# Two common PSUM banks instead of one: the attention output of eight tiles packed into one bank and a spare corner

### Which function is being tuned?

```python
xn = layernorm(x)                               # x: 2 x 1024 x 256
kv_c = xn @ W_kv_down                           # rank 64
q_c = xn @ W_q_down                             # rank 192
# 16 query heads on 4 key/value heads, rotary part of 64, plain part of 128
attn = softmax(causal(q @ k.T * 192 ** -0.5))
att = (attn @ v).reshape(2, 1024, 2048) @ W_o
# feed-forward with int8-valued weights and activations, one scale per tensor / per channel
h = gelu(quant_linear(xn, w1, b1))              # 1024 inner
out = x + att + quant_linear(h, w2, b2)
```

### What was edited?

The output of tile 0 of a head goes to columns 1920 to 1984 of PSUM, in score bank 3, a place that no score uses once tiles 0 and 4 have changed places in their unit; the other seven tiles go to bank 5. Bank 6 becomes a second common bank: from the first user in the loop on, users take bank 6 and 7 in turn, each waiting for the user two before it. Tile 0's products move to the start of slot 5, and its normalising to slot 0 of the step after, where the scores of slot 2 wait for it. The two pairs of output products of a pair of heads change order, and each now waits for its own turned tiles.

```diff
-UNITS = ((7,), (3,), (6,), (5, 1), (2,), (4, 0))
+UNITS = ((7,), (3,), (6,), (5, 1), (2,), (0, 4))
 NS = len(UNITS)
 WIDE = [P * sum(i + 1 for i in unit) for unit in UNITS]
 LAST_OF = [sum(len(unit) for unit in UNITS[:u + 1]) for u in range(NS)]
 
 
-COLS = {7: 0, 3: 4 * CH, 6: 2 * CH, 5: 0, 1: 6 * P, 2: 4 * CH, 4: 2 * CH + P, 0: 2 * CH + 6 * P}
+COLS = {7: 0, 3: 4 * CH, 6: 2 * CH, 5: 0, 1: 6 * P, 2: 4 * CH, 0: 2 * CH, 4: 2 * CH + P}
+FIRST_HEAD = 3 * CH + 3 * P
...
-            usual += [(3, "out", 0), (5, "out", 1)]
+            usual += [(3, "out", 2), (5, "out", 3)]
         if r == 2 and n > REP:
-            usual += [(2, "out", 2), (5, "out", 3)]
+            usual += [(2, "out", 0), (5, "out", 1)]
...
+ONE_BANK = MISC_BASE
+BANK_OF = [7 if i < ONE_BANK or i >= MISC_END else 6 + i % 2 for i in range(MISC_END + 2)]
+USERS_AHEAD = [BANK_OF[:i].count(b) for i, b in enumerate(BANK_OF)]
...
-        head, misc = bank[5:7], bank[7]
+        rest_of_head, first_of_head = bank[5][:, 0:7 * VC], psum[:, FIRST_HEAD:FIRST_HEAD + VC]
+
+        def misc_bank(idx):
+            return bank[BANK_OF[idx]]
...
+        def misc_used(idx):
+            return S["misc6_used" if BANK_OF[idx] == 6 else "misc7_used"]
...
-            def normalise(m, half):
-
-                hb = head[half][:, 0:4 * VC].rearrange("p (t c) -> p t c", c=VC)
-                rc, odd = sm["recip"][:, 4 * half:4 * half + 4], m % 2
+            def normalise(m, first):
+
+                part = first_of_head if first else rest_of_head
+                hb = part.rearrange("p (t c) -> p t c", c=VC)
+                tiles, odd = (slice(0, 1) if first else slice(1, NT)), m % 2
+                rc = sm["recip"][:, tiles]
                 dve.wait_ge(S["pv_done"], NS * (m + 1))
                 dve.reciprocal(rc, hb[:, :, LAT]).then_inc(S["norm_step"], 1)
-                dve.wait_ge(S["norm_step"], 2 * m + (1 if half else 2))
-                if odd == 0 and m >= 2:
+                dve.wait_ge(S["norm_step"], 2 * m + (2 if first else 1))
+                if not first and odd == 0 and m >= 2:
                     dve.wait_ge(S["misc_full"], misc_index(m + 1, "turn", 0) + 1)
-                dve.tensor_tensor(o_norm[:, 4 * half:4 * half + 4, LAT * odd:LAT * odd + LAT], hb[:, :, 0:LAT],
-                                  rc.unsqueeze(2).broadcast_to([P, 4, LAT]), ALU.mult).then_inc(S["head_read"], 1)
-
-            def turn_low(pair, k, nth):
+                dve.tensor_tensor(o_norm[:, tiles, LAT * odd:LAT * odd + LAT], hb[:, :, 0:LAT],
+                                  rc.unsqueeze(2).broadcast_to([P, 1 if first else NT - 1, LAT]), ALU.mult)\
+                   .then_inc(S["head_read"], 1)
...
+            def turn_low(pair, k, nth, idx):
                 dve.wait_ge(S["o_hi_done"], nth)
                 c = slice(k * CH, (k + 1) * CH)
-                dve.tensor_tensor(o_lo[pair][:, c], misc[:, :], o_hi[pair][:, c], ALU.subtract).then_inc(S["misc_used"], 1)
+                dve.tensor_tensor(o_lo[pair][:, c], misc_bank(idx), o_hi[pair][:, c], ALU.subtract).then_inc(misc_used(idx), 1)
...
+                    if n >= 2 and j == 0:
+                        normalise(n - 2, True)
                     if n and j == NS - 1:
-                        normalise(n - 1, 1)
-                        normalise(n - 1, 0)
+                        normalise(n - 1, False)
...
+            def misc_free(idx):
+
+                if USERS_AHEAD[idx]:
+                    pe.wait_ge(misc_used(idx), USERS_AHEAD[idx])
...
-                pe.wait_ge(S["misc_used"], idx)
+                misc_free(idx)
                 w = wq[r]
                 c = slice(b * T + k * CH, b * T + (k + 1) * CH)
-                mm(misc[:, :], w[:, 0, :], qc_hi[:, c], True, False)
-                mm(misc[:, :], w[:, 0, :], qc_lo[:, c], False, False)
-                mm(misc[:, :], w[:, 1, :], qc_hi[:, c], False, False)
-                mm(misc[:, :], w[:, 2, :], qc_rest[:, c], False, False)
-                mm(misc[:, :], w[:, 3, :], qc_rest[:, c], False, True, S["misc_full"])
+                mm(misc_bank(idx), w[:, 0, :], qc_hi[:, c], True, False)
...
+                if u == 2 and n >= 2:
+                    pe.wait_ge(S["head_read"], 2 * (n - 1))
...
+            def values_of(m, u, tile, at):
+
+                o = first_of_head if tile == 0 else rest_of_head[:, (tile - 1) * VC:tile * VC]
+                for j in range(tile + 1):
+                    hi, lo = (pt[u][:, h * WIDE[u] // P + at + j, :] for h in range(2))
+                    v = kv_tok[:, NT * ((m % STEPS) // REP) + j, :]
+                    mm(o, hi, v[:, 0:VC], j == 0, False)
+                    mm(o[:, 0:LAT], hi, v[:, VC:VC + LAT], False, False)
+                    ins = mm(o, lo, v[:, 0:VC], False, j == tile)
+                return ins
+
             def values(m, u):
 
                 if m:
-                    pe.wait_ge(S["head_read"], 2 * m - (1 if u == 0 else 0))
+                    pe.wait_ge(S["head_read"], 2 * m - 1)
                 pe.wait_ge(p_in[u], 32 * (m + 1))
-                b, at = (m % STEPS) // REP, 0
-                for i in UNITS[u]:
-                    o = head[i // 4][:, (i % 4) * VC:(i % 4 + 1) * VC]
-                    for j in range(i + 1):
-                        hi, lo = (pt[u][:, h * WIDE[u] // P + at + j, :] for h in range(2))
-                        v = kv_tok[:, NT * b + j, :]
-                        mm(o, hi, v[:, 0:VC], j == 0, False)
-                        mm(o[:, 0:LAT], hi, v[:, VC:VC + LAT], False, False)
-                        ins = mm(o, lo, v[:, 0:VC], False, j == i)
-                    at += i + 1
-                ins.then_inc(S["pv_done"], 1)
+                at = 0
+                for tile in UNITS[u]:
+                    if tile:
+                        ins = values_of(m, u, tile, at)
+                    at += tile + 1
+                if 0 not in UNITS[u]:
+                    ins.then_inc(S["pv_done"], 1)
+
+            def first_values(m):
+
+                pe.wait_ge(S["lo_done"], min(NS * (m + 1) + 3, NS * LAST))
+                if m:
+                    pe.wait_ge(S["head_read"], 2 * m)
+                values_of(m, NS - 1, 0, 0).then_inc(S["pv_done"], 1)
 
             def turn_pair(k, idx, read):
 
                 pe.wait_ge(S["head_read"], read)
-                pe.wait_ge(S["misc_used"], idx)
+                misc_free(idx)
...
+            def out_tiles(k, entry, idx, turned):
+                pe.wait_ge(misc_used(turned), USERS_AHEAD[turned] + 1)
+                misc_free(idx)
+                out_product(misc_bank(idx), k, entry).then_inc(S["misc_full"], 1)
...
+                    if n and j == NS - 1:
+                        first_values(n - 1)
...
-                            turn_pair(k, idx, 2 * (n - 1))
+                            turn_pair(k, idx, 2 * (n - 1) - k)
                         else:
-                            out_tiles(k, 2 * g + 2 * (s // REP) - 2, idx)
+                            out_tiles(k, 2 * g + 2 * (s // REP) - 2, idx, misc_index(n - n % REP + 1, "turn", k // 2))
...
+                if i == 2:
+                    pe.wait_ge(S["misc6_used"], BANK_OF.count(6))
...
```

More of the change, by code:

```diff
@@ L237, in build @@
             prep_pe prep_act prep_dve prep_pool prep_sp
-            score_done max_done hi_done exp_done lo_done pv_done head_read misc_full misc_used
+            score_done max_done hi_done exp_done lo_done pv_done head_read misc_full misc6_used misc7_used
             rotated pool_step qhi_done qlo_done o_hi_done norm_step
@@ L444, in _, with rotate @@
             HR = ROPE // 2
-            def rotate(n, s, used):
+            def rotate(n, s, idx):
                 raw = q_raw[s % 2]
-                pool.wait_ge(S["misc_used"], used)
+                pool.wait_ge(misc_used(idx), USERS_AHEAD[idx] + 1)
                 pool.tensor_tensor(q_swap[0:HR, :], raw[HR:ROPE, :], sin_sb[HR:ROPE, :], ALU.mult)\
@@ L481, in _ @@
                 if n + 1 < LAST:
-                    rotate(n + 1, n + 1, misc_index(n - 1, "query", 1) + 1 if n else 4)
+                    rotate(n + 1, n + 1, misc_index(n - 1, "query", 1) if n else 3)
                 if n + 1 < LAST:
@@ L596, in query @@
                     act.wait_ge(S["qlo_done"], n - 1)
-                act.activation(q_raw[s % 2][:, k * CH:(k + 1) * CH], misc[:, :], ACT.Copy, scale=SCALE)\
-                   .then_inc(S["misc_used"], 1)
+                act.activation(q_raw[s % 2][:, k * CH:(k + 1) * CH], misc_bank(idx), ACT.Copy, scale=SCALE)\
+                   .then_inc(misc_used(idx), 1)
             def query_high(n, s):
@@ L611, in turned_integers @@
                 if kind == "x":
-                    ins = act.activation(qx_t[:, k % 2, k // 2 * CH:(k // 2 + 1) * CH], misc[:, :], ACT.Copy, bias=-MAGIC)
+                    ins = act.activation(qx_t[:, k % 2, k // 2 * CH:(k // 2 + 1) * CH], misc_bank(idx), ACT.Copy, bias=-MAGIC)
                 elif k < 2:
```

(69 more changed lines are left out.)

### What did one profiled run look like?

How to read it: one execution, slowest core, us unless ns; L and a number is a source line. 1 busy time by engine, 2 the same in 40 slices (tenths; PEclk the granted TensorE clock), 3 DMA queues, 4 the chain that set the end, 5 groups by cost and what they waited for, 6 DMA issues and landing times.

```text
span 769.7 us, 15784 instructions
## 1 busy us (share of the span) xinstructions
PE 646.9 (84%) x6279; PEld 507.0 (66%) x6282; DVE 536.8 (70%) x826; ACT 472.5 (61%) x728; POOL 449.1 (58%) x239
## 2 busy tenths in 40 slices
PE   7897577877798989898989898989888989896857
PEld 5675356655677767766776687668666767675535
DVE  6647367863677777776777676767676867676796
ACT  3463757654666666666667665766676667565553
POOL 2331463956467388738776867676676768640225
PEclk8785679887999999998999999999999999997979
DMA  9565047774697899778878888687888787677103
GB/s 267 194 227 218 9 94 151 144 139 101 140 202 147 140 170 158 133 129 175 165 140 141 148 150 138 136 145 161 143 151 135 144 136 143 119 130 134 25 0 110
DMA packets 326681, 108.35 MB, mean 141 GB/s; under 512 B 308880, under 2 KB 317648, under 8 KB 326480
## 3 DMA queue, kind: packets, MB, share of 16 engines
q1 hardware_dynamic: 325824, 106.75, 70.2%
q10 hardware_dynamic: 784, 0.59, 0.3%
HBM read 21.30 MB, written 10.49 MB: 41 GB/s over the span
## 4 chain that ended last, share of the span: by engine, by line
PE 45%; DVE 24%; ACT 16%; issue 8%; POOL 5%; DMA 2%; POOLq 0%; SPq 0%; ACTq 0%
PE psum L1038 43%; DVE small L848 10%; ACT psum L668 6%; ACT p_src L662 3%; DVE p_src L856 3%; DVE o_lo L874 3%; ACT o_hi L652 2%; DVE hid L1018 1%; DMA pt<-p_src 1%; DVE o_norm L868 1%; DVE small L987 1%; PE psum L1061 1%; DMA acc<-in_L_attn_x 1%; POOL res L504 1%; ACT w_split L624 1%
## 5 line engine op out<-in xcount | busy, mean ns | idle before, releaser
L662 ACT ACTIVATE p_src<-psum,small 128x1024 f16<-128x1024 f32 (+7 forms) x256 | 183.2, 741 | 213.5 <-DVE small L848 213.5
L848 DVE TENSOR_REDUCE small<-psum 128x1 f32<-128x1024 f32 (+7 forms) x256 | 186.8, 750 | 94.3 <-PE psum L1038 94.1
L856 DVE TENSOR_TENSOR p_src<-psum,p_src 128x1024 f16<-128x1024 f32 (+2 forms) x192 | 182.2, 949 | 31.7 <-ACT psum L668 31.7
L1038 PE MATMUL psum<-k_hi,q_hi 128*128 128x512 f32 (+2 forms) x384 | 163.6, 426 | 30.3 <-DVE p_src L856 15.7
L668 ACT ACTIVATE psum<-psum,small 128x1024 f32<-128x1024 f32 (+7 forms) x256 | 177.8, 717 | 0.0
L450 POOL TENSOR_TENSOR q_swap<-q_raw,sin_sb 32x1024 f32<-32x1024 f32 x31 | 74.0, 2388 | 145.0 <-ACT q_raw L597 130.4
L1038 PEld LDWEIGHTS psum<-kv_tok,pt 128*128 128x128 f16 x3456 | 122.3, 101 | 41.4 <-issue 28.1
L1038 PE MATMUL psum<-kv_tok,pt 128*128 128x65 f16 (+1 forms) x3456 | 141.6, 198 | 8.9 <-DMA pt<-p_src 5.0
L1038 PE MATMUL psum<-k_lo,q_hi 128*128 128x512 f32 (+2 forms) x384 | 136.1, 354 | 0.0
L1038 PE MATMUL psum<-k_hi,q_lo 128*128 128x512 f32 (+2 forms) x384 | 136.1, 354 | 0.0
L1038 PEld LDWEIGHTS psum<-k_hi,q_hi 128*128 128x128 f32 x384 | 78.3, 204 | 40.0 <-issue 10.4
(11 more groups left out here) (160 smaller groups left out, 939.7 us busy)
## 6 DMA issues: line engine op xcount, KB each, us to landing
pt<-p_src SPq DMA_TRANSPOSE x384, 3.2
wq_split<-w_split SPq DMA_DIRECT2D x4, 1024.0 KB, 5.8
k_rotated<-k_split SPq DMA_DIRECT2D x8, 512.0 KB, 3.9
wq<-wq_split SPq DMA_DIRECT2D x16, 256.0 KB, 3.2
acc<-in_L_attn_x SPq DMA_DIRECT2D x4, 512.0 KB, 7.6
ffn_t<-in_L_attn_W_o SPq DMA_DIRECT2D x1, 2048.0 KB, 19.6
k_hi<-k_rotated SPq DMA_DIRECT2D x8, 256.0 KB, 3.8
k_lo<-k_rotated SPq DMA_DIRECT2D x8, 256.0 KB, 4.4
```

Source lines behind the costliest of these rows:

```text
L662: ins = act.activation(p_src[u][:, 0, at:at + w], psum[:, COLS[i]:COLS[i] + w], ACT.Exp, bias=nb)
L848: dve.tensor_reduce(sm["mcol"][:, NT * (n % 2) + i:NT * (n % 2) + i + 1], psum[:, COLS[i]:COLS[i] + (i + 1) * P], AX.X, ALU.max, negate=True)\
L856: dve.tensor_tensor(p_src[u][:, 1, :], psum[:, o:o + WIDE[u]], p_src[u][:, 0, :], ALU.subtract)\
L1038: ins = pe.matmul(dst, lhs, rhs, start=start, stop=stop, skip_group_check=True)
```

### What were the times without the change?

| | before |
|---|---|
| median of the runs | 769.91 us |
| profiled execution, time | 771.49 us |
| its span | 769.7 us |
| PE busy | 646.9 us (84%) |
| DVE busy | 536.8 us (70%) |
| ACT busy | 472.5 us (61%) |
| POOL busy | 449.1 us (58%) |
| PE busy in 240 to 390 us / 390 to 540 us | 132.65 / 132.90 of 150 us |
| DVE busy in the same stretches | 109.36 / 108.22 of 150 us |
| granted TensorE clock in the same stretches | 0.97 / 0.99 |

### Faster or slower?

Faster: a run takes 3.7% less time than it did.

The changed kernel took 740.38 us (median of 11 runs, 733.49 to 742.02) where the kernel before took 767.55 us beside it (10 runs): a ratio of 0.9628 (95% interval 0.9594 to 0.9663), 27 us or 3.7% faster. The profiled executions have spans of 738.9 and 769.7 us, 30.8 us apart.

What follows compares the result with a forecast made beforehand. The prediction took PE as the busiest engine, idle mostly for the one common bank: 40 us of waits removed less 15 us given back is 25 us off, so 745 us, range 729 to 763 us.

Steps and rivals of the forecast that it cites:

- The main cause: In the 32 steps, most of PE's idle time comes from the one common bank: waits of 29.1, 6.6 and 5.0 us.
- The term removed: With two common banks in turn, about 40 us of PE's waits for reads that free bank 7 lose their cause.
- The matmuls stay the same: On PE, the change leaves the matmuls as they were; PE was busy 132.65 of 150 us in a middle stretch.
- The term given back: In the steps that turn tiles, 15 us of PE's removed waits return as waits for DVE's subtraction.
- The feared slower end: Tile 0's reciprocal and product on DVE before slot 2's scores add 19 us over 32 steps, to 789 us; slower: chance 0.03.

### Why was the prediction right, and which of its terms were off?

The prediction was 745 us: 40 us of PE's waits for the one common bank removed, 15 us given back as waits for DVE's subtraction, the matmuls unchanged. The kernel took 740.38 us, 27 us less than before.

**The main cause held.** Every product other than scores and outputs went through bank 7 and had to wait for the reader of the one before. From the start of the loop to its end these waits were 57.1 of the 91 us that PE waited in all, and they fell to 6.7 us. With the change kept and all such products put back on one bank the kernel took 763.76 us, 0.4% under the kernel before: the second bank is the gain. The packed output and the moved tile 0 make room for it; whether two banks would gain as much without the new order of the output products was not tried.

**The term removed was larger, and most of it paid in the first steps.** I counted 40 us, the three largest rows of such waits after 120 us. All of them together were 51.0 us there and 57.1 over the loop, and I did not ask in which steps they lie. In steps 0 to 4, where later keys and the integers of the feed-forward also pass through the bank, the waits for it fell from 21.3 to 2.9 us. These five steps gave 24.3 of the 30.8 us between the two profiles, and with two banks only in steps 0 to 8 the kernel already took 742.24 us.

**"The matmuls stay the same" missed their clock.** The count stayed, but PE was busy 18.4 us less in the profiled execution, 11.0 us of it in steps 0 to 4 (with 800 matmuls counted there before and 787 after), where the granted clock rose from 0.85 to 0.96. Not all of that is the bank's: with the rest of the change kept and one bank, the clock there was 0.91 with as many waits as in the kernel before. Between that kernel and the changed one, which run the same 787 matmuls in these steps, PE's busy time fell from 84.97 to 79.47 us, 5.5 of the 21.1 us by which the steps became shorter (111.1 to 90.0). The Trainium skill ("TensorE: Matmul & The Clock Gate", Part 1) says the clock has two levels, 1.2 and 2.4 GHz, and that activity releases the lower one. The rows agree: the three profiled kernels with one bank had 0.85, 0.87 and 0.91 in these steps, the four with two banks 0.93 to 1.00, and in one step of the kernel before the clock was at half, 0.50, right behind two waits for the bank of 2.28 and 3.19 us. That the idle time brings the clock down was read from these stretches and not tried by itself.

**The term given back had the wrong name.** Waits for the subtraction did not grow: 15.7 us before, 12.5 after, over the loop. What grew was PE's wait for transposed exponentials, from 3.2 to 33.3 us, and its wait for the normalising, from 0.8 to 6.0 us. In the steps from 5 to 30 the waits for the bank fell from 35.6 us, most of it the two lines below, to 3.8, and the steps became only 8.4 us shorter.

```profile
PE psum L1038 <- DVE o_lo L874: 27.0, 21, 1.9
...
PE psum L1038 <- ACT q_raw L597: 6.3, 6, 1.1
```

Twelve transposes a step go through one queue; an issue takes 1.27 us at the median whatever the unit, so twelve need 15.2 us of a step of 18.3 (475.7 us for 26 steps), in order, each behind the data it waits for. Before the change it was hardly less, 1.26 us an issue in steps of 18.6:

```profile
L356 SPq DMA_TRANSPOSE pt<-p_src x384: 1180/1258/4290, 93.5 to 711.3; - x192
```

All issues of these steps added up fill 428 of 484 us before and 434 of 476 after. So in the later steps the queue was a limit of nearly the same height as the bank, and taking away either one alone brought little: these 26 steps took 484.1 us before, 475.7 with the second bank, 483.5 with half of the transposes left out and one bank, and 445.3 with both. With the transposes of the low parts left out (the turned high part multiplied in their place) the changed kernel took 703.71 us, and the kernel before, given the same relief, 765.48 us: behind one bank a freer queue was worth 0.3%, behind two it is the next limit. With both parts of a unit in one transpose, all data kept, the changed kernel took 705.84 us, so what is short is the number of issues and not the rate of the data. The Trainium skill ("DMA: Bandwidth & Descriptors", Issuing engines are not separate DMA queues) calls the time to initiate a DMA "usually small relative to the DMA itself"; here it is 1.27 us beside 3.3 us from issue to landing, and being paid in order it decides.

**The feared slower end did not come.** Tile 0's normalising before the scores of slot 2 costs 0.16 + 0.23 us where 0.59 was allowed for, and the kernel with everything but the second bank was no slower than the kernel before. Of PE's 6.0 us of waits for the normalising, scores had 0.86 in two waits; the rest stands before the next head's products with the values.

So the mechanism of the gain was right, and that the forecast of the time came so close is in part luck, errors that nearly cancel: too little counted as removed, the clock not counted, and the given-back part too small and put in the wrong place.

### What carries over to other kernels?

A wait for a shared buffer is worth most where its users crowd: take the waits by step, not over the loop, and look at the granted clock of the same stretch, as idle time and slow matmuls came together here. Before counting what a removed wait brings, look at every queue that feeds the same engine and ask how much of a step its in-order work fills: the issues of the transposes filled 428 of 484 us of the later steps, a limit that showed as only 3.2 us of waits in the kernel before. Two limits of nearly the same height hide each other, and each alone seems worth little. Where such issues cost nearly the same whatever their width, join them.

### What did the runs show of the hardware that was not expected?

- An issue of a transpose on the sync queue took 1.27 us at the median for units of 384 to 1024 columns (1.21 to 1.34 us by unit and part), and 1.67 us for both parts at once, with twice the data.
- Joining the transposes, 384 to 192, took the changed kernel from 740.38 to 705.84 us with all data still moved, at a DMA share of 0.89 in the later steps.
- The granted clock of steps 0 to 4 was 0.85, 0.87 and 0.91 in three kernels with one common bank (21.3 to 23.5 us of waits for it), and 0.93, 0.96, 0.97 and 1.00 in four with two (2.4 to 2.9 us). Among kernels with nearly the same waits it still differed by 0.06 to 0.07.
